# Expert up products written as two products of 64 output rows on the two column halves of the array

**Profiler page.** The page is one execution under the profiler, slowest core; times in us unless marked ns, Lnnn a source line. Parts: engine busy times, 40 slices in busy tenths (PEclk is TensorE's granted clock), DMA queues, the critical chain, the costliest instruction groups (busy, mean ns, idle before and its releaser), DMA issues.

```text
span 643.7 us, 14467 instructions
## 1 busy us (share of the span) xinstructions
PE 544.0 (84%) x5359; PEld 306.4 (48%) x5359; DVE 384.7 (60%) x1100; ACT 370.2 (58%) x730; POOL 289.4 (45%) x500
## 2 busy tenths in 40 slices
PE   3697647698899999869998999967994878999996
PEld 1264335465677777424343334435872554333332
DVE  1244553645755677336978767755786863556555
ACT  2124343285688888858676677724774754454551
POOL 9342344123566565455666666645223871500000
PEclk9955555697999999898999999967895658999999
DMA  9961121000000004022343153200000000001101
GB/s 182 189 149 34 33 66 49 1 2 2 2 4 2 4 3 138 2 81 79 93 116 119 56 180 115 95 2 1 4 4 0 2 2 0 16 18 24 26 17 34
DMA packets 45718, 31.30 MB, mean 49 GB/s; under 512 B 34160, under 2 KB 35920, under 8 KB 45648
## 3 DMA queue, kind: packets, MB, share of 16 engines
q1 hardware_dynamic: 44592, 29.68, 18.3%
q0 software_dynamic: 1056, 0.68, 0.6%
HBM read 25.90 MB, written 4.46 MB: 47 GB/s over the span
## 4 chain that ended last, share of the span: by engine, by line
PE 66%; POOL 9%; DVE 9%; ACT 8%; issue 5%; DMA 2%; SPq 1%; DVEq 0%; POOLq 0%; ACTq 0%
PE bank L1581 59%; POOL rstd L653 4%; POOL xcat L694 2%; ACT arena L914 2%; PE bank L1699 2%; DMA stage<-in_x_dram 2%; ACT xn L829 2%; ACT x16all L793 1%; PE bank L1719 1%; PE bank L2096 1%; POOL late L725 1%; DVE xn L1230 1%; DVE late L1375 1%; SPq L579 1%; DVE xn L1490 1%
## 5 line engine op out<-in xcount | busy, mean ns | idle before, releaser
L1581 PE MATMUL bank<-x16all,whi 128*128 128x512 f16 (+1 forms) x320 | 112.4, 385 | 3.2 <-ACT arena L914 2.0
L1581 PE MATMUL bank<-x16all,wlo 128*128 128x512 f16 (+1 forms) x320 | 111.1, 380 | 0.0
L914 ACT ACTIVATE arena<-bank,b1c,wscale 128x512 f32<-128x512 f32 x128 | 90.5, 782 | 10.3 <-PE bank L1581 10.2
L725 POOL TENSOR_TENSOR late<-late 128x512 f32<-128x512 f32 x48 | 60.9, 1268 | 58.8 <-DVE late L1375 58.8
L793 ACT ACTIVATE x16all<-bank 128x512 f16<-128x512 f16 (+1 forms) x64 | 38.5, 601 | 84.4 <-PE bank L1699 47.2
L1581 PE MATMUL bank<-arena,w 128*64 128x512 f32 x256 | 65.0, 621 | 4.3 <-DVE late L1375 4.3
L653 POOL TENSOR_TENSOR rstd<-rstd,minus_half 128x4 f32<-128x4 f32 x64 | 66.0, 1032 | 5.0
L1256 DVE COPY arena<-bank 128x512 f32<-128x512 f32 x80 | 52.7, 687 | 23.4 <-PE bank L1581 23.1
L1375 DVE SCALAR_TENSOR_TENSOR late<-bank,cols,stage 128x512 f32<-128x512 f32 x64 | 46.2, 738 | 25.0 <-issue 14.0
L1581 PEld LDWEIGHTS bank<-x16all,whi 128*128 128x128 f16 (+1 forms) x320 | 29.6, 104 | 65.5 <-ACT arena L914 23.8
L694 POOL TENSOR_TENSOR xcat<-xn,xcat 128x256 f16<-128x256 f32 x64 | 43.2, 681 | 30.3 <-ACT xcat L793 30.1
(11 more groups left out here) (233 smaller groups left out, 1019.0 us busy)
## 6 DMA issues: line engine op xcount, KB each, us to landing
stage<-expert_weights SPq DMA_DIRECT2D x128, 128.0 KB, 3.0
stage<-in_x_dram SPq DMA_DIRECT2D x8, 576.0 KB, 7.6
tokens<-late SPq DMA_DIRECT2D x8, 256.0 KB, 2.2
h<-tokens SPq DMA_DIRECT2D x8, 256.0 KB, 3.0
out_dram<-h SPq DMA_DIRECT2D x16, 128.0 KB, 2.0
arena<-in_L_ffn_W_dram SPq DMA_DIRECT2D x2, 256.0 KB
x32all<-in_L_attn_Wo_dram SPq DMA_DIRECT2D x2, 128.0 KB, 6.1
w<-in_L_ffn_W_dram POOLq DMA_DIRECT2D x1, 256.0 KB, 8.7
```

The costliest lines, as they stand in the source:

```text
L725: nc.gpsimd.tensor_tensor(y[:, 0, :], y[:, 0, :], y[:, k, :], ALU.add).then_inc(tree_step, 1)
L914: nc.scalar.activation(gbuf[:, ck.u, e, :], bank_of(ck, "up", f"e{e}")[:, :], ACT.Gelu, bias=b1c[:, e:e + 1], scale=scale_of(wscale, "W1") ...
L1581: return mm(out, lhsT, rhs, start=start, stop=stop)
```

**Timings so far.**

| what | value |
| --- | --- |
| time, median of 3 runs | 644.93 us (644.89 to 646.15) |
| time of the profiled execution | 645.54 us |
| its span in the trace | 643.7 us |
| PE (TensorE products) busy | 544.0 us, 84% of the span |
| PEld (TensorE weight loads) busy | 306.4 us, 48% |
| DVE (VectorE) busy | 384.7 us, 60% |
| ACT (ScalarE) busy | 370.2 us, 58% |
| POOL (GpSimd) busy | 289.4 us, 45% |
| chain that ended last, share of PE | 66% |
| granted TensorE clock over the span | 0.861 of full speed |

**Reference program.**

```python
xn = (x - mu) * jax.lax.rsqrt(var + EPS) * gamma + beta
...
for e in range(E):      # E = 8 experts, D = 64 features in, H = 128 hidden
    h = jax.nn.gelu(jnp.einsum('bsd,dh->bsh', xn, W1[e]) + b1[e], approximate=False)
    y_e = jnp.einsum('bsh,hd->bsd', h, W2[e]) + b2[e]
    y = y + y_e * w_full[..., e, None]
```

**Change tried.** Each product of 128 output rows becomes two of 64 output rows, one for partitions 0 to 63 of the bank and one for partitions 64 to 127. Both read the same 512 moving columns. The order is `whi` lower half, `whi` upper half, `wlo` lower half, `wlo` upper half; the semaphore is raised by the last.

```diff
+            def two_halves(bk, xs, name, lo):
+
+                a = SEG[name][0] + lo
+                for i, w in enumerate((whi, wlo)):
+                    for half in (0, 64):
+                        last = fmm(bk[half:half + 64, :], w[:, a + half:a + half + 64], xs, start=(i == 0), stop=(i == 1))
+                return last
+
             def moe_up(ck, e):
                 ring.wait_free(pe, ck, "up", f"e{e}")
-                two_pass(bank_of(ck, "up", f"e{e}")[:, :], x16all[:, ck.c * CN:ck.c * CN + CN], "W1", H0 * e, H0 * e + H0,
-                         True).then_inc(ring_full, 1)
+                two_halves(bank_of(ck, "up", f"e{e}"), x16all[:, ck.c * CN:ck.c * CN + CN], "W1", H0 * e).then_inc(ring_full, 1)
```

**Estimate beforehand.** The prediction took TensorE's issue order to bound the expert stage, except for some bank waits. About zero for the 256 pairs and 0.3 to 1 us for the 64 restarts led to 645.4 us, with a range of 644.2 to 648.0 us.

**Effect.** Run time went up by 0.55%.

The changed kernel took 646.62 us, the median of 14 runs (644.56 to 650.31), against 643.99 us for the kernel before on the same chips (median of 14, 640.46 to 646.15). The ratio of the times is 1.0055, with a 95% interval of 1.0036 to 1.0074: about 3.5 us slower, by 2.3 to 4.8 us. The ratio follows the means of the runs (647.01 and 643.36 us, 3.65 us apart) more closely than the two medians, which are 2.6 us apart.

A forecast was written before the change was run, and what follows sets the result against it.

The forecast's parts named there:

- within 0.2%: Whole kernel: the outcome that its time changes by at most 0.2% either way; chance 0.68.
- the outcome with a chance of 0.24: Whole kernel: the outcome that it becomes slower by over 0.2%; chance 0.24.
- A pair of half-width products of 512 columns: Expert stage up products: a pair runs side by side in 0.21 to 0.22 us; sum over 256 pairs about zero.
- The restart of a group after a wait: Groups of four experts: 64 restarts at 0.01 to 0.03 us each, half hidden in bank waits, 0.3 to 1 us.
- What is left is the restart: Expert stage: with pairs costing about zero, only the 64 restarts add time, 0.3 to 1 us.
- TensorE's own issue order sets the pace: Expert stage, 360 to 390 us: TensorE busy 29.53 of 30 us, so added up time mostly reaches the end.
- Nothing becomes faster: Expert stage: no gain, since GELU gets its banks no earlier; faster by over 0.2% had a chance of 0.08.
- The fear that both halves, reading the same columns, would run one after the other: Up products, strongest slow case: 256 times 0.21 us, 54 us more, about 699 us; no chance of its own given.

**Why the prediction was right and where it failed.**

The prediction gave 645.4 us in a range of 644.2 to 648.0, and "within 0.2%" a chance of 0.68. The measured 646.62 us lies in the range, but the kernel is 0.55% slower (0.36 to 0.74%), the outcome with a chance of 0.24. The forecast loss was about 0.5 us, the measured one 3.5 us. That the time fell in the range is partly luck: the range stood on 644.93 us, the median of three runs of the kernel before, and the 14 runs measured beside the changed kernel have a median of 643.99 us. On 644.93 us the measured ratio gives 648.5 us, just outside.

The main cause: the eighth expert's up product became half width while the fold behind it stayed full width, and each change of width costs TensorE about 0.10 us, with the next weight load held back too. The piece from the eighth expert to the end of the fold lies on a loop over four engines that sets the chunk's period: the fold releases VectorE, VectorE releases GpSimd, GpSimd writes `xcat`, TensorE transposes it, ScalarE copies that and then frees the bank for the eighth expert. Per chunk that is 0.12 us more between the eighth expert and the fold (0.56, was 0.44) and 0.10 us more in the fold (1.03, was 0.93); over 14 chunks of the expert stage the time grew from 133.85 to 137.03 us, and over the twelve of them that run at a granted clock of 1.00 in both from 111.19 to 113.83 us. With only the eighth expert in pairs, one eighth of the change, the kernel was just as slow (ratio to before 1.0056) and the 14 chunks took 136.71 us. With the eighth expert alone put back to full width they took 134.18 us.

- A pair of half-width products of 512 columns was said to cost what one full product costs, 0.21 to 0.22 us. Right: the pairs start 0.21 to 0.22 us apart.
- The restart of a group after a wait was said to cost 0.01 to 0.03 us, partly hidden. Right in itself: the first step is 0.24 us where it was 0.22 to 0.23.
- "What is left is the restart" is the step that failed. That sentence left only some waits at a group's start to add up, and the sum had no term for the change of width. That change was worth about 0.20 of the 0.22 us per chunk, half of it at the fold's first product and half in the fold. The trace of before showed it: from the last up product to the down products, full to half, the step is 0.31 us (393.07 to 393.38) where up products step 0.21 to 0.22. I had read the rows inside one kind of work and not the ones at its borders. The Trainium skill, "TensorEngine Tiling (Array Packing)", Tiling Modes, Key Properties, says that changing the tiling mode drains TensorE. The traces agree in that a change between 128 and 64 columns delays the next product, by about 0.10 us in either direction at a granted clock of 1.0; how far the engine empties they don't show.
- "TensorE's own issue order sets the pace", so that time added to the up products is mostly time at the end, was half right. The changed kernel also saves two changes of width per chunk (down to up 1.77 us, was 1.87; last up to down 0.22, was 0.31), and nothing came of it: the transposes behind them start 0.26 us after GpSimd has completed their input `xcat`, before and after the change. TensorE was busy 29.53 of 30 us and still not what ended every wait. Only the piece from the eighth expert to the end of the fold lies on the loop, and there every hundredth counted in full.
- "Nothing becomes faster" was right for the whole kernel and wrong for those two borders.
- The fear that both halves, reading the same columns, would run one after the other did not come true: no pair did.

The number and the length of the up products' own weight loads are out as a cause. The Trainium skill, "TensorEngine Tiling (Array Packing)", says under Tile-to-Partition Mapping, Restrictions, that column tiling disables Fast Weight Load. The trace neither shows nor excludes that, and it would not matter here: the pair of loads overlaps and takes 0.11 us where the full load took 0.10, under a product of 0.21 us, and with seven eighths of the narrow products in place the 14 chunks took only 0.33 us more than before.

Not settled: with the eighth expert at full width the kernel stayed 0.23% above before (0.07 to 0.40%; the medians are 0.10% apart), of which the 14 chunks explain 0.05%. The split of the fold's loss between the change of width and the load held back was not taken apart either.

**What to carry to other kernels.**

When products are split over column halves, list the sequence of array widths, not only the cost of the pairs: each change of width costs about 0.10 us and stops the next load from going ahead, unless it falls into a wait that is there anyway. Read that price from the borders between kinds of work in the trace before the change, and then ask for each border whether it lies on the loop that sets the period. Neighbours should share a width: with the fold in pairs too, the kernel took 637.2 us, 0.87% less than before by the ratio; that gain comes from the fold itself, which releases VectorE 0.36 us sooner.

**What the runs showed of the hardware that was not expected.**

A change between 128\*128 and 128\*64 products delays the first product behind it by about 0.10 us both ways, at the granted clock of 1.0. Ahead of a float32 product with 128 weight columns, it costs another 0.10 us; there the load starts with the product and not 0.21 us before it, which is the likely reason.

A float16 load of 64 columns takes as long as one of 128 (0.11 and 0.10 us). Even so, splitting paid for the fold. As four short float32 products (eight records) of 64 moving columns with 128 weight columns, it reached the next products after 0.93 us, and as eight with 64 weight columns on the two halves after 0.47 us. About 0.10 us of that is the change of width behind it, which went away; VectorE, which waits for the fold alone, starts after 1.04 and after 0.68 us. That the loads set the pace there (the eight load records span 1.08 us before, the sixteen about 0.7 us) and that the loads of the two halves overlap is my reading; no run took it apart.
